# A four-layer graph network on one core: histogram over two engines, run sums in PSUM, a split set beside the gathers, an adding scatter, and blocks that end without a drain

## The chip, the cores and the metric

One core of one Trainium2 chip. The metric is the device time of one launch in microseconds; the median of three runs of the kernel before is 6623.97 (6621.54 to 6624.39). A profiled execution of the same kernel gives the rows below.

## The reference

50,000 nodes with 256 features in float32 (x), 50,000 edges as src and dst (dst is sorted, src is random) with one weight each. Four layers, each of the form x = layernorm(x + layer(x)):

```
gin:  h = segment_sum(x[dst], src) + x;   layer = (h @ W1 + b1) @ W2 + b2
gcn:  two convolutions with self loops,   segment_sum((h W)[src] / sqrt(deg deg), dst)
hop:  concat(x, A x, A A x) @ W + b,      A x = segment_sum(weight * x[dst], src)
gat:  per node a softmax over 4 heads of left[src] + right[dst], times x[dst] @ W, summed over the heads
```

## The kernel before

Everything is tiled by 128 partitions with T = 392 columns each; item p*T + t lies in partition p, column t. One tile is one column (128 rows of 256 floats). Loops run over NG = 49 groups of G = 8 tiles with rings of R = 4 buffers (run_groups, L52). Each stage is a block with one hand-written program for each engine (gpsimd = POOL, vector = DVE, scalar = ACT, tensor = PE, sync = SP), ordered by semaphores; the order of the work of an engine is the order in its program. A block ends when all engines have met; semaphores are then given back behind one more barrier (L117 to L119). The stages in order:

- constants (L182); then for the key src: split (L272), histogram (L396), place (L415), sorted_tables (L618).
- split: DVE fills tables, SP loads key, next key, other end (and the weight) in three pieces each (L324 to L327), DVE then turns keys into floats and into key = hi*392 + lo (L308 to L313).
- histogram: per tile of keys DVE builds two one-hots by comparing an iota with hi and lo (hot_tile, L337), PE adds their product into one PSUM bank (count_group, L345), so that bank[hi, lo] counts keys. prefix (L354) makes of it the running sums: "end", the row in which a node's run of sorted edges ends, or, for a node without edges, row NP = 50,176, which holds zeros; "present" is 1 where a node has edges.
- place: each record is scattered to its sorted row by POOL, 128 rows at a time (L600); it runs only where the keys are unsorted, so for src and not for dst.
- edge_phase (L675; gin_e, gcn1_e, gcn2_e): POOL gathers the 128 rows that the edges of a tile point to (L149), DVE adds each to the sum of the run so far (L743), SP stores groups of sums to `runs` (L764). Runs that cross from one partition into the next are mended at the end: PE makes the carry (L781), POOL gathers the rows to mend (L712), DVE adds (L752), POOL scatters them back (L714). Index copies for two groups ahead are made by DVE between its groups (copy_ahead, L89); POOL waits for them and for rows that DVE has used up.
- In gin_e the histogram of dst and the preparation of the weights run beside the gathers (`beside`, `prepare`): DVE makes one-hots between its sums, and PE and DVE stop at groups 1 and 3 for the weights' products, which wait for fourteen loads of SP.
- node_phase (L1042; gin_n, gcn1_n, gcn2_n, hop_n): POOL gathers each node's run sum by "end"; for the first three, from the fifth group on, in a form with a bounds check (L155) that leaves out rows of nodes without edges; DVE multiplies by present and adds x (L1282); PE transposes and multiplies; ACT and DVE normalise; SP loads and stores. hop_n gathers all rows in the plain form (L149).
- hop_phase (L787; hop1, hop2): gather, weigh by ACT into PSUM, run sum by DVE (L987), product by PE, the same mending at the end (L848 to L853).
- gat_phase (L1539): two gathers a tile.

```
def gather_present(e, out, table, index, rows):                 # L153
    return e.indirect_dma_start(..., bounds_check=rows - 1, oob_is_err=False)
...
e.wait_ge(wrote, 1)                                             # L711, end of POOL's program in edge_phase
gather(e, fixed[:, :], runs[:, :], tabs["fix_row"][:, 0:1]).then_inc(fix_got, 16)
e.wait_ge(fix_sum, 1)
e.indirect_dma_start(out=runs[:, :], out_offset=..., in_=fixed[:, :], in_offset=None).then_inc(fix_put, 16)
e.wait_ge(fix_put, 16)
```

Of the kernel before, what the change touches and what calls it, by code (L numbers as in the profile page):

```python
# [30 lines left out]
G = 8  # L31
# [76 lines left out]
def semaphores(nc, ctx, name):  # L108


    taken = []

    def sem(n):
        taken.append(nc.alloc_semaphore(f"{name}_{n}"))
        return taken[-1]

    def give_back():  # L117
        nc.clear_and_free_semaphores(taken)
        nc.all_engine_barrier()  # L119

    ctx.callback(give_back)
    return sem
# [59 lines left out]
def constants(nc, c, runs, tables):  # L182

    s = c.s
    with ExitStack() as ctx:
# [9 lines left out]
        block = ctx.enter_context(nc.Block())  # L195
# [42 lines left out]
class EdgeSort:  # L238
# [32 lines left out]

    def split(self, key_dram, other_dram, weight_dram=None, key_kept=None, other_kept=None):  # L272

        nc, c, s, sem = self.nc, self.c, self.s, self.sem
        T = s.T
        key_i, other_i, next_i, falls, key_f = self.key_i, self.other_i, self.next_i, self.falls, self.key_f
        hi, lo, tmp, rec = self.hi, self.lo, self.tmp, self.rec
        own, loaded, link = sem("own"), sem("loaded"), sem("link")
        with nc.Block() as block:
            @block.vector  # L280
            def _(e):
                n = [0]

                def then(ins):

                    n[0] += 1
                    ins.then_inc(link, 1)
                    e.wait_ge(link, n[0])


                e.tensor_copy(key_i[:, :], c.node_f[:, :])
                e.memset(rec[:, :, :], 0.0)
                e.memset(tmp[:, :], 0.0)
                e.tensor_scalar(next_i[:, :], c.node_f[:, :], 1.0, None, ALU.add)
                then(e.memset(other_i[:, :], 0))
                e.sem_inc(own, 1)
                e.wait_ge(loaded, 16 * (12 if weight_dram is not None else 9))

                then(e.tensor_tensor(out=lo[:, :], in0=key_i[:, :], in1=next_i[:, :], op=ALU.is_gt))
                then(e.tensor_reduce(out=falls[:, :], in_=lo[:, :], axis=AX.X, op=ALU.add))  # L300
                e.tensor_copy(key_f[:, :], key_i[:, :]).then_inc(link, 1)
                n[0] += 1
                then(e.tensor_copy(rec[:, :, 1], other_i[:, :]))
                then(e.tensor_copy(rec[:, :, 2], tmp[:, :]))
                if key_kept is not None:
                    e.tensor_copy(key_kept[:, 0:T], key_i[:, :])
                    e.tensor_copy(other_kept[:, 0:T], other_i[:, :])
                then(e.tensor_scalar(tmp[:, :], key_f[:, :], (T - 1) / 2, 1.0 / T,  # L308
                                     ALU.subtract, ALU.mult))
                then(e.tensor_scalar(hi[:, :], tmp[:, :], ROUND, ROUND, ALU.add, ALU.subtract))  # L310
                e.scalar_tensor_tensor(out=lo[:, :], in0=hi[:, :], scalar=-float(T), in1=key_f[:, :],
                                       op0=ALU.mult, op1=ALU.add)
                e.tensor_copy(rec[:, :, 0], key_f[:, :])  # L313

            @block.sync
            def _(e):
                e.wait_ge(own, 1)
                pieces = [(key_dram, key_i, 0), (key_dram, next_i, 1), (other_dram, other_i, 0)]
                if weight_dram is not None:
                    pieces.append((weight_dram, tmp, 0))  # L320
                cut = (P - 1) * T
                for src, dst, ahead in pieces:
                    body = src[ahead:cut + ahead].rearrange("(p t) -> p t", t=T)
                    e.dma_start(dst[0:112, :], body[0:112, :]).then_inc(loaded, 16)  # L324
                    e.dma_start(dst[112:127, :], body[112:127, :]).then_inc(loaded, 16)
                    e.dma_start(dst[127:128, 0:s.last - ahead],
                                src[cut + ahead:s.N].rearrange("(a t) -> a t", a=1)).then_inc(loaded, 16)  # L327
# [26 lines left out]
    def prefix(self, e):  # L354
# [11 lines left out]
        e.wait_ge(self.counted, T)  # L366
        then(e.tensor_copy(count[1][:, :], self.hist_ps[:, 0:T]))
# [17 lines left out]
        then(e.tensor_scalar(tabs["present"][:, :], count[1][:, :], 1.0, None, ALU.min))  # L385
# [10 lines left out]
    def histogram(self):  # L396

        s = self.s
        with self.nc.Block() as block:
            @block.vector  # L400
            def _(e):
                def body(g, b):
                    self.hot_group(e, g, b)
                    for t in range(G):
                        self.hot_tile(e, g, b, t)

                run_groups(e, s, body)
                self.prefix(e)

            @block.tensor  # L410
            def _(e):
                run_groups(e, s, lambda g, b: self.count_group(e, g, b))
                self.totals(e)

    def place(self):  # L415
# [27 lines left out]
        with nc.If(unsorted > 0), nc.Block() as block:  # L443
# [166 lines left out]
        with nc.Else(), nc.Block() as block:  # L610
# [7 lines left out]
def sorted_tables(nc, c, name, rec_dram, tabs):  # L618
# [3 lines left out]
    with ExitStack() as ctx:  # L622
# [9 lines left out]
        with nc.Block() as block:  # L632
# [1240 lines left out]
```

## Time and profile before

| | us |
|---|---|
| median of the runs | 6623.97 |
| the profiled execution | 6625.22 |
| its span, first to last instruction | 6623.4 |
| POOL busy | 4597.4 (69%) |
| DVE busy | 4367.4 (66%) |
| PE busy | 4222.5 (64%) |
| ACT busy | 3074.2 (46%) |

No engine is busy all the time, so the shares of the whole span say little; the stages differ in what limits them, and busy time is read stage by stage. A group of instructions stands in one row with its busy time, the mean of one, and the idle time of its engine just before them with what ended it; "issue" is idle time in which the engine waited for nothing that the profile shows. An indirect DMA's time on POOL is that of its issue; the data land later. Rows of a queue (POOLq and the like) are the instructions of an engine's sequencer, DRAIN among them, which do not count as busy. The span of matmuls includes their pipeline, so several overlap.

### The profile page before, as it was taken

The page shows a single profiled execution, that of the slowest core. Times are in us where ns is not written, and L with a number is a line of the kernel's source. Part 1 is how long each engine was busy: PE and PEld are TensorE (multiplying, and loading weights), DVE is VectorE, ACT ScalarE, POOL GpSimd, SP SyncE. Part 2 cuts the span into 40 slices and gives each one's busy share as a digit, 9 for nine tenths or more (in the row PEclk, how much of TensorE's full clock was granted, in tenths as well). Part 3 has the DMA queues.
Part 4 walks back from the last instruction along what each step waited for, and adds up shares of the span by engine and source line. Part 5 has one row for each costly group of instructions (what it writes and reads, how often), then busy time and mean ns, then how long its engine had stood idle before and what let it go on. Part 6 is the DMA issues. An engine that isn't in the chain of part 4 may idle for free. (4 is left out here: it accounts for less than half of the span.)

```text
span 6623.4 us, 105007 instructions
## 1 busy us (share of the span) xinstructions
PE 4222.5 (64%) x19699; PEld 2996.7 (45%) x19699; DVE 4367.4 (66%) x14710; ACT 3074.2 (46%) x8088; POOL 4597.4 (69%) x4727
## 2 busy tenths in 40 slices
PE   7888333399910058840028887997998887666665
PEld 2444100077710046630015555776776776444443
DVE  9999566599944433334348886665665776677776
ACT  0788100066610035520018886554665666555555
POOL 0577677577767767767766665776776776777775
PEclk7999655599955579975569999998999999888787
DMA  0000366599956677766668887998998998445544
GB/s 5 2 2 2 111 202 202 177 246 256 257 194 205 208 234 251 253 204 209 205 214 308 312 306 262 320 318 282 319 317 252 307 312 282 137 154 160 162 155 136
DMA packets 398460, 1397.47 MB, mean 211 GB/s; under 512 B 113530, under 2 KB 173249, under 8 KB 291720
## 3 DMA queue, kind: packets, MB, share of 16 engines
q1 hardware_dynamic: 184616, 936.43, 39.4%
q0 software_dynamic: 213728, 459.79, 25.7%
q8 instruction: 37, 0.61, 0.0%
q14 instruction: 79, 0.65, 0.0%
HBM read 884.03 MB, written 570.66 MB: 220 GB/s over the span
## 5 line engine op out<-in xcount | busy, mean ns | idle before, releaser
L1235 ACT ACTIVATE gcn_n_hT<-gcn_n_hT_ps 128x256 f32<-128x256 f32 x784 | 300.1, 383 | 1404.9 <-PE gcn_n_hT_ps L1173 1403.7
L149 POOL DMA_INDIRECT gcn_e_rows<-z,gcn_e_index x784 | 756.7, 965 | 281.3 <-issue 224.2
L155 POOL DMA_INDIRECT gcn_n_A<-runs,gcn_n_index x720 | 736.4, 1023 | 282.6 <-issue 200.1
L899 PE MATMUL hop_e_out_ps<-w_hop,hop_e_hT 128*128 128x260 f32 x3136 | 836.3, 390 | 0.0
L1186 PE MATMUL gcn_n_out_ps<-w_gcn,gcn_n_hT 128*128 128x256 f32 x3136 | 813.0, 382 | 0.0
L743 DVE SCALAR_TENSOR_TENSOR gcn_e_run<-gcn_e_run,gcn_e_flag,gcn_e_rows 128x256 f32<-128x256 f32 x784 | 382.0, 487 | 594.4 <-DMA gcn_e_rows<-z,gcn_e_index 574.6
L781 PE MATMUL gcn_e_carry<-gcn_e_run,dst_fix 128*128 128x256 f32 x4 | 2.4, 715 | 1020.8 <-DVE gcn_e_run L743 1020.8
L600 POOL DMA_INDIRECT sorted_src<-src_rec_now,src_pos_now x392 | 378.2, 965 | 331.9 <-DVE src_pos_now L467 221.3
L1282 DVE SCALAR_TENSOR_TENSOR gcn_n_h<-gcn_n_A,gcn_n_factor,gcn_n_X 128x256 f32<-128x256 f32 x784 | 358.5, 479 | 356.9 <-DMA gcn_n_A<-runs,gcn_n_index 321.8
L899 PEld LDWEIGHTS hop_e_out_ps<-w_hop,hop_e_hT 128*128 128x128 f32 x3136 | 540.6, 192 | 67.5 <-ACT hop_e_hT L931 11.1
L1186 PEld LDWEIGHTS gcn_n_out_ps<-w_gcn,gcn_n_hT 128*128 128x128 f32 x3136 | 539.0, 192 | 41.9
L1629 PE MATMUL gat_out_ps<-w_gat,gat_hT 128*128 128x260 f32 x1568 | 529.6, 471 | 1.5 <-ACT gat_XT L1657 1.2
L149 POOL DMA_INDIRECT gin_e_rows<-in_x,gin_e_index x392 | 394.8, 1007 | 153.2 <-issue 118.2
L149 POOL DMA_INDIRECT hop_e_rows<-x,hop_e_index x392 | 370.6, 945 | 160.2 <-issue 111.8
L149 POOL DMA_INDIRECT gat_A<-x,gat_index x392 | 370.5, 945 | 150.4 <-issue 118.6
L1173 PE MATMUL gcn_n_hT_ps<-ident,gcn_n_h 128*128 128x128 f32 x1568 | 322.1, 288 | 234.6 <-DVE gcn_n_h L1282 227.4
L781 PEld LDWEIGHTS gcn_e_carry<-gcn_e_run,dst_fix 128*128 128x128 f32 x4 | 1.0, 312 | 1021.6 <-DVE gcn_e_run L743 1021.6
L149 POOL DMA_INDIRECT hop_n_A<-hops,hop_n_index x392 | 370.7, 946 | 129.3 <-issue 114.6
L149 POOL DMA_INDIRECT hop_e_rows<-runs,hop_e_index x392 | 370.6, 945 | 127.7 <-issue 107.8
L149 POOL DMA_INDIRECT gat_L<-scores,gat_index x392 | 369.9, 944 | 119.4 <-issue 117.5
L155 POOL DMA_INDIRECT gin_n_A<-runs,gin_n_index x360 | 373.9, 1039 | 109.8 <-issue 96.9
L1640 PE MATMUL gat_hT_ps<-ident,gat_A 128*128 128x128 f32 x784 | 195.7, 340 | 388.0 <-DMA gat_L<-scores,gat_index 387.9
(338 smaller groups left out, 12397.6 us busy)
## 6 DMA issues: line engine op xcount, KB each, us to landing
runs<-gcn_e_run SPq DMA_DIRECT2D x98, 1024.0 KB
gcn_n_X<-z SPq DMA_DIRECT2D x98, 1024.0 KB
x<-gcn_n_O SPq DMA_DIRECT2D x49, 1040.0 KB
hop<-hop_e_made SPq DMA_DIRECT2D x49, 1040.0 KB
hop_e_first_made<-hop SPq DMA_DIRECT2D x49, 1040.0 KB
hops<-hop_e_made SPq DMA_DIRECT2D x49, 1040.0 KB
hop_n_X<-x SPq DMA_DIRECT2D x49, 1040.0 KB
runs<-gin_e_run SPq DMA_DIRECT2D x49, 1024.0 KB, 4.2
```

Source lines behind the costliest of these rows:

```text
L149: return e.indirect_dma_start(out=out, out_offset=None, in_=table, in_offset=bass.IndirectOffsetOnAxis(ap=index, axis=0))
L155: return e.indirect_dma_start(out=out, out_offset=None, in_=table, in_offset=bass.IndirectOffsetOnAxis(ap=index, axis=0), bounds_check=row ...
L600: e.indirect_dma_start(out=rec_dram[:, :], out_offset=bass.IndirectOffsetOnAxis(ap=pos_now[b][:, t:t + 1], axis=0), in_=rec_now[b][:, t, : ...
L743: e.scalar_tensor_tensor(out=run[b][:, t, :], in0=before, scalar=flag[b][:, t:t + 1], in1=rows[b][:, t, :], op0=ALU.mult, op1=ALU.add).the ...
L781: e.matmul(carry_ps[:, 0:D], tabs["fix"][:, :], run[(NG - 1) % R][:, G - 1, :], start=True, stop=True).then_inc(carried, 1)
L899: last = e.matmul(out_ps[o][:, 0:WIDE], hT[t % RINGS][:, k, :], weight[:, k, :], start=(k == 0), stop=(k == KC - 1))
L1173: last = e.transpose(hT_ps[o][:, k, :], src[:, k * P:(k + 1) * P], c.ident[:, :])
L1186: last = e.matmul(dst, hT[o][:, k, :], weight[:, k, :], start=(k == 0 and bias is None), stop=(k == KC - 1))
L1235: e.activation(hT[o][:, :, :], hT_ps[o][:, 0:KC, :], ACT.Copy).then_inc(copied, 1)
L1282: e.scalar_tensor_tensor(out=h[t % 4][:, :], in0=A[b][:, t, :], scalar=factor[b][:, 2, t:t + 1], in1=X[b][:, t, :], op0=ALU.mult, op1=ALU. ...
L1629: last = e.matmul(out_ps[t % 2][:, 0:WIDE], hT[t % 2][:, k, :], weight[:, k, :], start=(k == 0), stop=(k == KC - 1))
L1640: last = e.transpose(hT_ps[t % 2][:, k, :], A[b][:, t, k * P:(k + 1) * P], c.ident[:, :])
```

## The change

All blocks end without GpSimd's drain and the barriers are of semaphores alone. The source histogram's left factor is no one-hot but Sign(column - hi + 0.5), made by ACT; the bank then holds signed sums, and one matmul with a matrix of differences (`differ`) turns them into counts. split is cut into a DVE part and an SP part; for dst it runs at the head of gin_e instead of in a block of its own, and the fill of `rec` moves behind the signal to SP. In edge phases the run sums are written to PSUM and ACT copies them to SBUF; the last group is stored in four pieces. The mending scatters the carry with an add in the DMA, without gather and sum. gin_n and gcn1_n take the plain gather and a plain add; gcn2_n keeps the form with bounds.

```diff
     def give_back():
         nc.clear_and_free_semaphores(taken)
-        nc.all_engine_barrier()
+        nc.all_engine_barrier(sem_only=True)
...
-        with nc.Block() as block:
+        with nc.Block(no_gpsimd_drain=True) as block:
...
+    def split_vector(self, e, sems, weighted=False, key_kept=None, other_kept=None):
...
         e.tensor_copy(key_i[:, :], c.node_f[:, :])
-        e.memset(rec[:, :, :], 0.0)
         e.memset(tmp[:, :], 0.0)
         e.tensor_scalar(next_i[:, :], c.node_f[:, :], 1.0, None, ALU.add)
         then(e.memset(other_i[:, :], 0))
         e.sem_inc(own, 1)
+        then(e.memset(rec[:, :, :], 0.0))
         e.wait_ge(loaded, 16 * (12 if weighted else 9))
...
     def histogram(self):
...
+                e.tensor_tensor(out=differ[:, 1:P], in0=c.ident[:, 1:P], in1=c.ident[:, 0:P - 1],
+                                op=ALU.subtract).then_inc(differ_set, 1)
+                e.tensor_tensor(out=differ[:, 0:1], in0=c.ident[:, 0:1], in1=c.ident[:, P - 1:P],
+                                op=ALU.add).then_inc(differ_set, 1)
+                e.wait_ge(differ_set, 2)
+                e.tensor_scalar(differ[:, :], differ[:, :], 0.5, None, ALU.mult).then_inc(differ_set, 1)
+
+                def body(g, b):
+                    if not first(g):
+                        e.wait_ge(self.first_hot, (g - R + 1) * G)
+                        e.wait_ge(stepped, (g - R + 1) * G)
+                    e.tensor_scalar(self.lh[b][:, :, 2], cols(self.hi, g), -1.0, 0.5, ALU.mult, ALU.add)
+                    e.tensor_copy(self.lh[b][:, :, 1], cols(self.lo, g)).then_inc(self.lh_ready, 1)
+                    e.wait_ge(self.lh_ready, g + 1)
+                    for t in range(G):
+                        if later(g):
+                            e.wait_ge(self.counted, g * G + (t + 1 - G))
+                        e.tensor_scalar(self.hot_lo[t][:, :], c.iota_free[:, :], self.lh[b][:, t, 1:2], None,
+                                        ALU.is_equal).then_inc(self.first_hot, 1)
...
+                e.wait_ge(self.counted, T)
+                e.tensor_copy(self.count[0][:, :], self.hist_ps[:, 0:T]).then_inc(running, 1)
+                self.prefix(e, self.at_ps[1], differed)
+
+            @block.scalar
...
+                        e.activation(step[t][:, :], c.iota_free[:, 0:P], ACT.Sign,
+                                     bias=self.lh[b][:, t, 2:3]).then_inc(stepped, 1)
...
+                        e.matmul(self.hist_ps[:, 0:T], step[t][:, :], self.hot_lo[t][:, :],
...
+                e.matmul(self.at_ps[1][:, 0:T], differ[:, :], self.count[0][:, :], start=True, stop=True
+                         ).then_inc(differed, 1)
...
-def edge_phase(nc, c, name, table, tabs, runs, beside=None, prepare=None):
+def edge_phase(nc, c, name, table, tabs, runs, beside=None, prepare=None, beside_of=None):
...
+        RUNS, OPEN = 4, R * G - 1 if prepare else 0
+        run_ps = prepare[3] if prepare else [
+            ctx.enter_context(nc.psum_tensor(f"{name}_run_ps{t}", [P, 512], F32)) for t in range(RUNS)]
...
+                e.wait_ge(fix_sum, 1)
                 e.wait_ge(wrote, 1)
-                gather(e, fixed[:, :], runs[:, :], tabs["fix_row"][:, 0:1]).then_inc(fix_got, 16)
-                e.wait_ge(fix_sum, 1)
                 e.indirect_dma_start(out=runs[:, :],
                                      out_offset=bass.IndirectOffsetOnAxis(ap=tabs["fix_row"][:, 0:1], axis=0),
-                                     in_=fixed[:, :], in_offset=None).then_inc(fix_put, 16)
+                                     in_=fixed[:, :], in_offset=None, compute_op=ALU.add).then_inc(fix_put, 16)
...
                 def body(g, b):
                     copy_ahead(s, g, b, copies)
+                    if beside and isinstance(g, int) and g == 0:
+                        beside.split_vector(e, split_sems)
...
-                        before = run[b][:, t - 1, :] if t else run[(b - 1) % R][:, G - 1, :]
+                        before, out = run_ps[(t - 1) % RUNS][:, 0:D], run_ps[t % RUNS][:, 0:D]
+                        if isinstance(g, int) and g * G + t < OPEN:
+                            out = run[b][:, t, :]
...
+                        if not (isinstance(g, int) and g * G + t < OPEN + RUNS):
+                            e.wait_ge(copied, g * G + (t + 1 - RUNS))
-                        e.scalar_tensor_tensor(out=run[b][:, t, :], in0=before, scalar=flag[b][:, t:t + 1],
+                        e.scalar_tensor_tensor(out=out, in0=before, scalar=flag[b][:, t:t + 1],
...
-                e.wait_ge(fix_got, 16)
                 e.wait_ge(carried, 1)
-                e.tensor_tensor(out=fixed[:, :], in0=carry_ps[:, 0:D], in1=fixed[:, :], op=ALU.add
-                                ).then_inc(fix_sum, 1)
+                e.tensor_copy(fixed[:, :], carry_ps[:, 0:D]).then_inc(fix_sum, 1)
...
+            @block.scalar
...
+                    e.activation(run[b][:, t, :], run_ps[t % RUNS][:, 0:D], ACT.Copy).then_inc(copied, 1)
...
             @block.sync
             def _(e):
+                if beside:
+                    beside.split_sync(e, split_sems, *beside_of)
...
+                        for q in range(G // Q):
+                            e.wait_ge(copied, g * G + (q + 1) * Q)
+                            e.dma_start(view[:, g * G + q * Q:g * G + (q + 1) * Q, :],
+                                        run[b][:, q * Q:(q + 1) * Q, :]).then_inc(ended[q], 16)
...
-                        if first(g) or not summed_in:
+                        if first(g) or present is None:
                             ins = gather(e, A[b][:, t, :], runs[:, :], index[b][:, t:t + 1])
...
+                    if present is None:
+                        e.tensor_tensor(out=h[t % 4][:, :], in0=A[b][:, t, :], in1=X[b][:, t, :], op=ALU.add
+                                        ).then_inc(added, 1)
```

hop_phase's mending changes like that of edge_phase. In the edge phases PE's carry and SP's store wait for `copied` in place of `summed`. The calls of node_phase for gin_n and gcn1_n no longer pass `present`, and the table of src is dropped.

## Rows read from the trace of the kernel before

**Rows 1.** Stages: length, busy PE, PEld, DVE, ACT, POOL, clock, DMA share, GB/s

```profile
19.00:191.00 172.00, 147.76 (x391) 39.22 (x392) 166.27 (x880) 0.00 (x0) 0.00 (x0) 0.73 0.00 0
747.00:1262.00 515.00, 211.73 (x465) 53.22 (x465) 357.64 (x1397) 0.00 (x0) 394.78 (x392) 0.51 0.62 203
1304.00:1829.00 525.00, 479.99 (x2671) 384.00 (x2671) 477.37 (x1706) 330.75 (x798) 405.14 (x392) 0.98 0.93 253
5083.00:5575.00 492.00, 436.54 (x2265) 359.78 (x2266) 347.38 (x1304) 326.23 (x788) 370.70 (x392) 0.96 1.00 306
```

**Rows 2.** Gathers and scatters of POOL: groups, and gcn1_n's by tile

```profile
L149 POOL DMA_INDIRECT hop_e_rows<-x,hop_e_index x392 | 370.6, 945 | 160.2 <-issue 111.8 <-DVE hop_e_index L956 45.7 <-DVE hop_e_run L987 2.7
L149 POOL DMA_INDIRECT gcn_e_rows<-z,gcn_e_index x784 | 756.7, 965 | 281.3 <-issue 224.2 <-DVE gcn_e_index L726 43.1 <-DVE gcn_e_run L743 14.0
L149 POOL DMA_INDIRECT gin_e_rows<-in_x,gin_e_index x392 | 394.8, 1007 | 153.2 <-issue 118.2 <-DVE gin_e_index L726 34.0 <-DVE gin_e_run L743 0.9
L600 POOL DMA_INDIRECT sorted_src<-src_rec_now,src_pos_now x392 | 378.2, 965 | 331.9 <-DVE src_pos_now L467 221.3 <-issue 110.7
L155 POOL DMA_INDIRECT gcn_n_A<-runs,gcn_n_index x360: 994/998/1292, 2413.3 to 2890.5; - x180
```

**Rows 3.** Source histogram: its matmuls by tile; placement's first instructions and ACT's, timeline

```profile
L349 PE MATMUL src_hist<-src_hot_lo,src_hot_hi x392: 339/506/509, 19.5 to 191.0; 128*128 128x392 f16 x196
199.77 1.28 ACT L566 ACT_TABLE_LOAD   x1 [199.77 <-PEq L399]
199.95 1.67 PE L504 MATMUL src_hist<-src_offset,ident 128*128 128x392 f32 x2 [6.09 <-PEq L399]
200.34 0.78 DVE L489 TENSOR_SCALAR src_hot_lo<-iota_free,src_lh 128x392 f16<-128x392 f16 x3
402.85 0.39 ACT L566 ACTIVATE src_apart<-iota_free,src_lh 128x128 f16<-128x128 f16 x1
403.14 0.39 ACT L576 ACTIVATE src_hot_hi<-src_apart,onesT 128x128 f16<-128x128 f16 x1
```

**Rows 4.** End of gcn1_e, timeline; then the drains of POOL's queue by block

```profile
2355.84 0.34 SPq L764 DMA_DIRECT2D runs<-gcn_e_run  x1
2360.00 0.94 POOL L149 DMA_INDIRECT gcn_e_fixed<-runs,dst_fix_row  x1 [7.00 <-SPq L769]
2363.48 1.00 POOL L714 DMA_INDIRECT runs<-gcn_e_fixed,dst_fix_row  x1 [2.53 <-DVE gcn_e_fixed L752]
2371.72 1.31 SPq L1098 DMA_DIRECT2D gcn_n_X<-z  x3
L443 POOLq DRAIN  x1: 8547/8547/8547, 714.8 to 714.8; - x1
L698 POOLq DRAIN  x3: 4789/4794/4794, 1274.9 to 3418.0; - x3
L834 POOLq DRAIN  x2: 4793/4796/4798, 4556.3 to 5076.3; - x2
```

**Rows 5.** Split of dst and start of gin_e, timeline

```profile
733.26 0.36 DVE L291 CAST dst_key_i<-node_f 128x392 int32<-128x392 f32 x1 [0.70 <-PEq L119]
733.90 1.36 DVE L292 MEMSET dst_rec<- 128x1568 f32 x1 [0.27 <-issue]
746.33 0.27 DVE L721 MEMSET gin_e_run<- 128x256 f32 x1 [0.69 <-DVEq L279]
747.51 0.98 POOL L149 DMA_INDIRECT gin_e_rows<-in_x,gin_e_index  x1 [34.05 <-DVE gin_e_index L726]
```

**Rows 6.** Run sums of DVE by tile, gcn's and hop's

```profile
L743 DVE SCALAR_TENSOR_TENSOR gcn_e_run<-gcn_e_run,gcn_e_flag,gcn_e_rows x784: 483/485/551, 1860.5 to 3407.2; 128x256 f32<-128x256 f32 x196
L987 DVE SCALAR_TENSOR_TENSOR hop_e_run<-hop_e_run,hop_e_flag,hop_e_weighed_ps x392: 469/480/483, 4051.4 to 5059.8; 128x256 f32<-128x256 f32 x196
```

**Rows 7.** End of gin_e, timeline: the carry and the prefix's first instruction

```profile
1265.27 1.06 PE L781 MATMUL dst_at<-gin_e_run,src_fix 128*128 128x256 f32 x2
1271.89 0.56 DVE L367 COPY dst_count<-dst_hist 128x392 f32<-128x392 f32 x1
```

More of the change, by code:

```diff
@@ new lines, in split_vector @@
+        e.tensor_scalar(next_i[:, :], c.node_f[:, :], 1.0, None, ALU.add)
+        then(e.memset(other_i[:, :], 0))
+        e.sem_inc(own, 1)
+        then(e.memset(rec[:, :, :], 0.0))
+        e.wait_ge(loaded, 16 * (12 if weighted else 9))
+        then(e.tensor_tensor(out=lo[:, :], in0=key_i[:, :], in1=next_i[:, :], op=ALU.is_gt))
+        then(e.tensor_reduce(out=falls[:, :], in_=lo[:, :], axis=AX.X, op=ALU.add))
+        e.tensor_copy(key_f[:, :], key_i[:, :]).then_inc(link, 1)
+        n[0] += 1
@@ new lines, in split_vector, with split_sync @@
+        then(e.tensor_copy(rec[:, :, 0], key_f[:, :]))
+    def split_sync(self, e, sems, key_dram, other_dram, weight_dram=None):
+        s = self.s
+        T = s.T
+        own, loaded, _ = sems
+        e.wait_ge(own, 1)
+        pieces = [(key_dram, self.key_i, 0), (key_dram, self.next_i, 1), (other_dram, self.other_i, 0)]
+        if weight_dram is not None:
+            pieces.append((weight_dram, self.tmp, 0))
+        cut = (P - 1) * T
+        for src, dst, ahead in pieces:
+            body = src[ahead:cut + ahead].rearrange("(p t) -> p t", t=T)
+            e.dma_start(dst[0:112, :], body[0:112, :]).then_inc(loaded, 16)
+            e.dma_start(dst[112:127, :], body[112:127, :]).then_inc(loaded, 16)
+            e.dma_start(dst[127:128, 0:s.last - ahead],
+                        src[cut + ahead:s.N].rearrange("(a t) -> a t", a=1)).then_inc(loaded, 16)
@@ L293, in _ @@
[L293 to L301, printed above, removed]
@@ L311, in _ @@
-                e.scalar_tensor_tensor(out=lo[:, :], in0=hi[:, :], scalar=-float(T), in1=key_f[:, :],
-                                       op0=ALU.mult, op1=ALU.add)
-                e.tensor_copy(rec[:, :, 0], key_f[:, :])
+                self.split_vector(e, sems, weight_dram is not None, key_kept, other_kept)
             @block.sync
             def _(e):
-                e.wait_ge(own, 1)
-                pieces = [(key_dram, key_i, 0), (key_dram, next_i, 1), (other_dram, other_i, 0)]
@@ L319, in _ @@
[L319 to L327, printed above, removed]
+                self.split_sync(e, sems, key_dram, other_dram, weight_dram)
```

177 lines of the change are left out of this document (115 added, 62 removed).

## The prediction

> **What bounds the kernel now.** I first cut the span into its stages and read busy time by stage [rows 1]. In every phase that gathers rows, POOL is the engine without slack: it issues one indirect DMA per tile of 128 rows, 392 a phase, and its busy time plus the 0.30 us that "issue" leaves before each gather (118 us for the 392 of gin_e [rows 2]) fills the stage: in gin_n 405 and 118 us against 525. PE, DVE and ACT are below that, closest in gin_n (PE 480 of 525). So a phase costs 392 times the POOL period plus a tail in which POOL waits. The second view is therefore the gathers' groups, with the mean of one behind the busy time [rows 2]: the plain gather takes 945 ns beside the hop's run sums, so its period is 1.25 us, but 965 in gcn1_e and gcn2_e and 1007 in gin_e; with bounds it is 1034 in gin_n (405 us over 392). The third view is the key histogram, which has no DMA [rows 3]; the fourth the ends of phases, where all engines wait on a chain through POOL and where the queue's drains can be read by block [rows 4].
>
> **Histogram of the source keys.** Before, DVE makes both one-hots of a tile and the 392 matmuls run from 19.5 to 191.0, 0.437 us a tile [rows 3]. After, DVE makes one (three take 0.78, so 0.23 each, 2.1 us a group of eight with the two copies ahead), ACT makes the step matrix by Sign with a bias column. The nearest row is ACT's Square of the same shape: 0.39 long, and the next starts 0.29 later. PE shows 339 ns at 2.4 GHz and 506 at 1.2; the difference of 167 is half of 392 columns, so 0.33 us a matmul at the low level, 0.16 at the high one; the granted mean was 0.73 [rows 1]. ACT sets 0.29 at the high level, PE at least 0.33 at the low one. Bounds 0.29 (114 us) and, with a weight load of 0.10 uncovered (39.2 us over 392 [rows 1]), 0.43 (169 us). I take 0.31, midway between ACT's 0.29 and PE's 0.33, since both levels were granted here: 122 us against 172, minus 50. The new start costs about 1 (a table load of 1.3 ahead of the first Sign, part of it beside three small DVE operations), the final difference matmul 1.7 at the cold price of L504 plus a copy of 0.6, and the dropped "present" table saves 0.4. Net **-47** (bounds -55 and 0).
>
> **Source split and placement.** The memset of rec, 1.4 us (its twin stands in [rows 5]), moves behind the signal that lets SP load: -1.4. Placement's POOL waits for its last scatters and then, from 714.8, drains for 8.5 us [rows 4] while all others wait at the block's end: -8.5 (bounds 0 to -8.5).
>
> **Destination split inside gin_e.** Its block begins at 733.3, gin_e's at 746.3, and POOL's first gather is 1.2 us into that phase [rows 5]. After, the index copies still come first, so POOL starts 13 earlier. On DVE, behind the split's wait for its nine loads queue group 0's sums, the later index copies and both weight preparations; on SP the split's DMAs go ahead of fourteen weight loads, which the preparations on PE and DVE wait for. POOL has three groups' indices at once: 24 gathers, 30 us, before it needs the fourth group's, while the split holds DVE for the 13 us of its old block at most. I charge 1 for an index copy that comes late once. **-12** (bounds -13 and 0, where POOL waits out all that DVE has taken on).
>
> **Run sums in PSUM.** The sum then reads one SBUF operand instead of two; hop's sum reads PSUM and takes 480 ns (median), the SBUF form 485 [rows 6], so DVE pays nothing that shows; ACT, idle in gin_e [rows 1] and without work in the other two, copies each tile back, and a ring of four banks covers that; were a copy late, DVE would hold back its next sums and index copies, and POOL with them. What changes is POOL: 965 against 945 ns, and the sums are the only large DVE work there. 19 x 784 = **-14.9**. In gin_e the stretch is 61 ns, from sums and one-hots together; the one-hots stay. Ends: 19 ns as in gcn (7.6 us) and all 61 (24). Placement runs 1.25 one-hots a tile beside sums fed from PSUM, and its scatters take 965: at most 20 for those, 30 for two, leaving 31: **-12**. The Trainium skill, SBUF — State Buffer, "Who interferes with whom", says that VectorE work with two SBUF inputs contends only with a GpSimd operation that reads SBUF, and infers that writing DMA descriptors is not held up by it; by that rule the two terms of this part would be 0 and the sum 27 us smaller. The 965 against 945 speaks against it here.
>
> **Plain gathers in gin_n and gcn1_n.** The bounded form has a median of 998 [rows 2], the plain one 945 to 946. 52 x 360 x 2 = **-37** if the stretch above the median stays (36 ns in gin_n, 31 in gcn1_n, whose 360 starts span 477.2 us); the add loses its scalar but keeps two SBUF inputs, so I leave it. Bounds: 0 (something else sets the pace) and -62 (no stretch). Rows that no edge ends at are then fetched from the zero row: 253 GB/s in 525 us is 133 MB, less twice 51.4 for loads and stores leaves 30 of 51.4 MB, so 42% of the rows are new traffic, some 21,000 a phase. The cover is POOL's own period, since DVE takes a tile's rows some tiles after POOL asked for them: hop_n gathers by the same index, so 42% from one row, at 306 GB/s and 946 ns (371 us over 392). Without that cover DVE waits for landings, and PE, ACT and the stores behind it.
>
> **Ends of phases.** In gcn1_e [rows 4] the last store is issued at 2355.84, POOL gathers the fix rows at 2360.00, scatters at 2363.48, and SP starts the next phase at 2371.72; of that the drain is 4.8. Storing a quarter at the end saves about 1 net of ACT's copy (bounds 0 to -2); scattering with an add drops gather and sum, 3.5; the add's extra read of HBM is charged 0.5 (0 to 2.5, a whole landing); the drain goes, 4.8. 8.8 twice: **-17.6**. hop1 and hop2 keep their stores: 7.7 twice, **-15.5**. In gin_e the drain, 1274.9 to 1279.7, lies beside DVE's prefix, which sets the end and began only after the fix sum, at 1271.9; now it follows the carry matmul, which ended at 1266.3 [rows 7], and a copy of 0.5: **-5**. In node phases POOL is done a pipeline's length before DVE, ACT and SP, so the drain there has cover: 0. What is late next at these ends is the store's landing. Semaphore-only barriers: 0, as a boundary without a late drain leaves only 0.70 us idle in all [rows 5].
>
> **Sum:** 47 + 9.9 + 12 + 14.9 + 12 + 37 + 17.6 + 15.5 + 5 = 171, against the profiled execution's own 6625.2 (span 6623.4, 1.8 around it), which stands 1.25 above the median of the three runs: 6454 there, **6453 us** for the median.
>
> **Rivals.**
> *The drain is not saved but moved.* What POOL finishes in it may be owed by the next indirect DMA. For: no boundary here lacks it, and 8.5 and 4.8 come after the DMAs have landed. Against: nothing follows that needs it. Placement, gcn and hop lose 8.5 + 9.6 + 9.6: 6481. Chance 0.12.
> *The two node phases keep their length.* gin_n's DMA share is already 0.93 at 253 GB/s, its loads being in three pieces, and PE, 480 of 525, has little left. Against: hop_n at 306 GB/s, paced by POOL. 37 lost: 6490. Chance 0.14.
> *PE sets the histogram at 1.2 GHz*, 0.39 a tile: 31 lost, 6484. For: the low level was granted about half of the time. Against: with both levels granted the pace is the forecast's, and the 0.39 needs the low one and part of the weight loads in the open. Chance 0.10.
> *The sums do not stretch the gathers.* The other DVE work of gcn1_e, the small copies of flags and indices, would, and the one-hots in gin_e; all of it stays, so 14.9 + 12 are lost: 6480. Against: hop has such copies too, at 945 ns. Chance 0.05. It is what the rule of the Trainium skill, SBUF — State Buffer, leads to.
> *Slower.* The zero row: 42% of each gather then reads one 1 KB row in HBM, and if these reads queue, landing sets the pace of gin_n and gcn1_n. The kernel turns slower once that eats the 134 us left without the plain-gather gain: over 43,000 reads, 3.1 ns each; at 4 ns 172 us, 6662. Against: hop_n reads one row as often and is not longer than 1.255 us a tile (492 us). Chance 0.03.
>
> **Numbers.** The forecast has 0.56; its own range is 6430 to 6475 (histogram and gin_e between their bounds). The rivals on the faster side end at 6490; with the low bounds of histogram (10), gin_e (12) and some of the stretch (10) the range reaches from 6420 to 6500. About 0.2% (13 us) is what a measurement tells from no change: faster 0.95, same 0.02, slower 0.03.
>
> **What would show it.** Right: matmuls of the source histogram over some 122 us; gathers of gcn1_e and gcn2_e at 946 ns, of gin_e near 976, of gin_n and gcn1_n near 980 and all of the plain form; gin_e's first gather 1 to 2 us after the sorted tables; scatter to next phase 3 to 4 us instead of 8.2. Wrong: a first gather after a boundary that is some us late or long, node phases that still need 520 us, DVE waiting on landings in gin_n, or PE at 1.2 GHz and without gaps in the histogram.

## The result, and the profile after

The changed kernel takes 6523.87 us (median of four, 6513.29 to 6531.2) against 6622.76 for the kernel before: a ratio of 0.985, 95% interval 0.9833 to 0.9867. The forecast was 6453, range 6420 to 6500. So the kernel became faster by 99 us where 171 were forecast, and the time lies outside the range. The profiled execution took 6522.42 (span 6520.7).

Stages of the changed kernel: length, busy PE, PEld, DVE, ACT, POOL, granted clock, DMA share, GB/s. They are the source histogram, placement, gin_e's gathers, gin_n's gathers, gcn1_e, gcn1_n as far as gcn2_e's first gather, and hop_n's gathers:

```profile
20.00:134.00 114.00, 110.60 (x391) 37.41 (x390) 103.65 (x483) 113.41 (x389) 0.00 (x0) 1.00 0.00 0
160.00:690.00 530.00, 445.83 (x1905) 246.00 (x1903) 440.71 (x2234) 414.72 (x1326) 374.98 (x391) 0.93 0.03 3
702.00:1204.00 502.00, 212.20 (x465) 53.28 (x465) 364.44 (x1406) 136.40 (x356) 382.79 (x392) 0.51 0.64 209
1243.00:1756.00 513.00, 472.92 (x2622) 383.20 (x2622) 447.79 (x1627) 324.46 (x783) 382.10 (x392) 0.97 0.99 287
1792.00:2282.00 490.00, 0.00 (x0) 0.00 (x0) 201.40 (x483) 148.27 (x387) 370.35 (x392) 0.50 0.63 207
2296.00:2841.00 545.00, 454.34 (x2352) 358.77 (x2352) 160.11 (x492) 293.41 (x784) 379.40 (x393) 0.98 0.94 283
4987.00:5476.00 489.00, 436.97 (x2277) 360.48 (x2278) 348.60 (x1308) 327.78 (x793) 369.76 (x391) 0.97 1.00 309
```

Against [rows 1], the histogram has shrunk from 172 us to 114 with PE at its full clock, and gin_e's gathers from 515 to 502. But gin_n's 525 became only 513, at a DMA share of 0.99. (The DMA share is the mean busy share of the 16 DMA engines.) Placement, which the change does not touch but for the drain at its end, takes 530; before, its 392 scatters ran from 216.03 to 712.50, so 496.5.

The gathers' groups, to be read beside [rows 2]:

```profile
L149 POOL DMA_INDIRECT gcn_e_rows<-z,gcn_e_index x784 | 740.7, 945 | 304.8 <-issue 226.5 <-DVE gcn_e_index L801 66.7 <-DVE gcn_e_run_ps L824 11.6
L149 POOL DMA_INDIRECT gin_e_rows<-in_x,gin_e_index x392 | 383.0, 977 | 131.7 <-issue 107.9 <-DVE gin_e_index L801 20.7 <-DVE prep_turn_ps L824 2.4
L149 POOL DMA_INDIRECT gin_n_A<-runs,gin_n_index x392 | 383.0, 977 | 160.1 <-issue 111.0 <-DVE gin_n_index L1371 43.9 <-DVE gin_n_h L1394 5.2
L666 POOL DMA_INDIRECT sorted_src<-src_rec_now,src_pos_now x392 | 376.2, 960 | 309.8 <-DVE src_pos_now L533 194.6 <-issue 115.3
```

The means are near those forecast: 945 in the gcn edge phases (946), 977 in gin_e (near 976), 977 in gin_n (near 980), 968 in gcn1_n (near 980; 379.40 us over 392 in its window above). So one gather became as cheap as forecast, and yet two phases did not get shorter by it.

All times between first and last starts of POOL's gathers and scatters, before and after, against the terms of the forecast:

| stretch | before | after | change | forecast |
|---|---|---|---|---|
| start to placement's first scatter | 216.0 | 158.5 | -57.5 | -48.4 |
| placement's scatters | 496.5 | 529.9 | **+33.4** | 0 |
| last scatter to gin_e's first gather | 35.0 | 13.4 | -21.6 | -20.5 |
| gin_e's gathers | 512.9 | 501.3 | -11.6 | -12 |
| gin_e's last gather to gin_n's first | 43.7 | 39.6 | -4.1 | -5 |
| gin_n's first gather to gcn1_e's first | 552.3 | 549.8 | **-2.5** | -18.7 |
| gathers of gcn1_e and gcn2_e | 992.7 | 976.9 | -15.8 | -14.9 |
| ends of gcn1_e and gcn2_e | 41.7 | 29.1 | -12.6 | -17.6 |
| gcn1_n's first gather to gcn2_e's first | 533.9 | 545.3 | **+11.4** | -18.7 |
| ends of hop1 and hop2 | 58.9 | 42.8 | -16.1 | -15.5 |
| all else | 3139.8 | 3134.1 | -5.7 | 0 |

Three rows (placement, gin_n, gcn1_n) carry the miss: 33.4 + 16.2 + 30.1 = 79.7 us, of which 11 came back elsewhere. In the two node phases the stretch from first to last gather did shrink, from 523.3 to 513.0 in gin_n and from 517.8 to 513.5 in gcn1_n; what follows the last gather grew, from 28.9 to 36.8 and from 16.2 to 31.8. POOL is done earlier, but the work behind it lags further.

**Placement.** DVE in the changed kernel at one turn of placement's loop (start, us, operation, and in brackets the idle time before it; lines between are left out at the dots):

```profile
438.08 0.08 DVE L526 DVE_READ_ACCUMULATOR src_picked<-src_at,src_hot_lo 128x1 f32 x1
441.05 0.17 DVE L540 COPY src_lh<-src_hi 128x8 f32 x1 [2.88 <-issue]
...
441.78 0.46 DVE L555 TENSOR_SCALAR src_hot_lo<-iota_free,src_lh 128x392 f16<-128x392 f16 x1 [0.21 <-DVE src_rec_now L543]
443.50 0.35 DVE L520 SCALAR_TENSOR_TENSOR src_same_key<-src_key,src_lh,before 128x128 f32<-128x128 f32 x1 [1.26 <-issue]
```

DVE stands still for 2.88 us at the branch back and for 1.26 a few instructions later, and the page of the profile knows no releaser ("issue"). PE, which stood idle for 4.76, then runs at its low level (a 128x392 f16 matmul takes 0.54 at 446.68, and took 0.33 at 438.69), and POOL waits 4.46 for its positions at 451.7. This comes about every 44 us, once in 32 tiles: the ten turns of the loop. The DMA queues in this stretch, first of the changed kernel, then of the kernel before (packets, MB, share):

```profile
q14 instruction: 109, 0.89, 0.6%
```

```profile
q14 instruction: 8, 0.07, 0.0%
```

A packet is 8 KB (0.89 MB over 109). In the trace of the changed kernel they come about ten to a turn. So the kernel before fetches the code of this stretch once, the changed one again at each turn.

**gin_n.** What its DVE waits for beside the gathers, in the changed kernel and in the kernel before (us in total, times, longest):

```profile
DVE gin_n_h L1394 <- DMA gin_n_X<-in_x: 29.0, 33, 3.5
```

```profile
DVE gin_n_h L1282 <- DMA gin_n_X<-in_x: 0.6, 2, 0.3
```

These are the loads of x, which come in three pieces; for its gathered rows DVE waits 18.8 us, before 30.2.

**gcn1_n.** Who waits in it, in the changed kernel, and its DMA queues (q1 carries SP's loads and stores, q0 POOL's gathers):

```profile
DVE gcn_n_h L1394 <- DMA gcn_n_A<-runs,gcn_n_index: 349.1, 170, 9.9
POOL gcn_n_A L149 <- DVE gcn_n_index L1371: 25.6, 22, 4.3
```

```profile
q1 hardware_dynamic: 14097, 102.64, 50.1%
q0 software_dynamic: 18816, 51.41, 44.1%
```

The same of the kernel before:

```profile
DVE gcn_n_h L1282 <- DMA gcn_n_A<-runs,gcn_n_index: 306.8, 89, 9.8
q0 software_dynamic: 18816, 30.53, 19.5%
```

DVE waits for landings (170 times, before 89), POOL for index copies, which stand behind those waits in DVE's program. The gathers' queue holds the DMA engines for 44.1% of the phase, before for 19.5%.

**End of gcn1_e**, to be read beside [rows 4]:

```profile
2280.88 0.94 POOL L149 DMA_INDIRECT gcn_e_rows<-z,gcn_e_index  x1 [0.30 <-issue]
2289.59 1.63 POOL L786 DMA_INDIRECT runs<-gcn_e_fixed,dst_fix_row  x1 [7.77 <-SPq L881]
2294.51 1.98 SPq L1207 DMA_DIRECT2D gcn_n_X<-z  x4
```

The scatter now starts 4.9 us ahead of the next phase, not 8.2 (3 to 4 were forecast); it takes 1.63 us in the adding form instead of 1.00, and it starts 8.7 after the last gather, where 8.2 and 3.5 stood before.

### The profile page after: what moved, and what is told of

Same layout as the page of the kernel before. It is cut to its first block and busy times, and to the rows that moved or that the text cites. A ratio compares the mean times of both kernels' runs of the same rounds, so it can differ in the third digit from the quotient of the medians.

```text
span 6520.7 us, 108210 instructions
## 1 busy us (share of the span) xinstructions
PE 4213.1 (65%) x19701; PEld 3004.1 (46%) x19701; DVE 4261.2 (65%) x14223; ACT 3627.1 (56%) x9625; POOL 4526.4 (69%) x4722
## 5 line engine op out<-in xcount | busy, mean ns | idle before, releaser
L149 POOL DMA_INDIRECT gcn_e_rows<-z,gcn_e_index x784 | 740.7, 945 | 304.8 <-issue 226.5
L824 DVE SCALAR_TENSOR_TENSOR gcn_e_run_ps<-gcn_e_run_ps,gcn_e_flag,gcn_e_rows 128x256 f32<-128x256 f32 x784 | 386.4, 493 | 576.1 <-DMA gcn_e_rows<-z,gcn_e_index 546.7
L841 ACT ACTIVATE gcn_e_run<-gcn_e_run_ps 128x256 f32<-128x256 f32 x784 | 300.2, 383 | 701.6 <-DVE gcn_e_run_ps L824 655.1
L1295 PEld LDWEIGHTS gcn_n_out_ps<-w_gcn,gcn_n_hT 128*128 128x128 f32 x3136 | 538.8, 192 | 41.1
L1745 PE MATMUL gat_out_ps<-w_gat,gat_hT 128*128 128x260 f32 x1568 | 529.9, 472 | 0.2
L149 POOL DMA_INDIRECT gcn_n_A<-runs,gcn_n_index x424 | 410.7, 969 | 152.8 <-issue 118.6
L155 POOL DMA_INDIRECT gcn_n_A<-runs,gcn_n_index x360 | 369.7, 1027 | 172.3 <-issue 91.1
```

Of the source, the lines that this page charges most:

```text
L149: return e.indirect_dma_start(out=out, out_offset=None, in_=table, in_offset=bass.IndirectOffsetOnAxis(ap=index, axis=0))
L155: return e.indirect_dma_start(out=out, out_offset=None, in_=table, in_offset=bass.IndirectOffsetOnAxis(ap=index, axis=0), bounds_check=row ...
L824: e.scalar_tensor_tensor(out=out, in0=before, scalar=flag[b][:, t:t + 1], in1=rows[b][:, t, :], op0=ALU.mult, op1=ALU.add).then_inc(summed, 1)
L841: e.activation(run[b][:, t, :], run_ps[t % RUNS][:, 0:D], ACT.Copy).then_inc(copied, 1)
L1295: last = e.matmul(dst, hT[o][:, k, :], weight[:, k, :], start=(k == 0 and bias is None), stop=(k == KC - 1))
L1745: last = e.matmul(out_ps[t % 2][:, 0:WIDE], hT[t % 2][:, k, :], weight[:, k, :], start=(k == 0), stop=(k == KC - 1))
```

## The experiments

The chip differs from call to call, and with it the lengths: the changed kernel's gcn1_n took 545.3 us in the first measurement and 530.5 in another. So totals are compared within a call, and stretches by their own length.

**First call: where the code lies, and the rows without an edge.** e1_pad puts memsets into DVE's program ahead of placement:

```
+        if weighted:
+            for k in range(96):
+                e.memset(key_f[:, k:k + 1], 0.0)
         then(e.memset(rec[:, :, :], 0.0))
```

> The changed kernel with 96 memsets of one column on DVE while the source split waits for its loads; they do nothing but stand in DVE's code ahead of placement, which lies 96 instructions further on. Theory 'code position': placement's loop on DVE is fetched anew at each of its turns because of where it now lies; then the 391 periods of its scatters go from 530 us back to 497 (its length in the kernel before), the ten gaps of 4 to 5 us between scatters go, the instruction queue's packets in that stretch fall from 109 to about 8, and the time falls by 32 to 36, to about 6489. Rival 'placement itself was slowed' (by the histogram's last work, the barriers or PE's clock ahead of it): the gaps and the 530 us stay, time within 3 us of the changed kernel's.

e8_before_pad does the same, 196 times, in the kernel before.

> The kernel before with 196 memsets of one column on DVE while the source split waits for its loads, nothing else: placement's loop on DVE then lies, modulo 256 instructions, where it lies in the changed kernel. Theory 'code position': the ten gaps appear in the kernel before, placement's scatters go from 497 to about 530 us, the instruction queue's packets in that stretch from 8 to some 109, time up by 30 to 38 (at most 4 of it the memsets), to about 6656. Rival 'placement itself was slowed by the change': 497 us stay and the time rises by at most 4.

Placement's scatters in e1_pad, then in e8_before_pad (duration ns min/median/max, first and last start):

```profile
L669 POOL DMA_INDIRECT sorted_src<-src_rec_now,src_pos_now x392: 956/962/1153, 159.0 to 671.9; - x196
```

```profile
L603 POOL DMA_INDIRECT sorted_src<-src_rec_now,src_pos_now x392: 954/958/1148, 217.9 to 747.9; - x196
DVE src_lh L477 <- issue: 25.6, 10, 2.7
DVE src_same_key L457 <- issue: 12.8, 10, 1.4
```

The kernel before, moved by 196 instructions, shows both stalls, ten times each, and 530.0 us; it became slower by 39.7 (6646.01 against 6606.3). That alone puts the loss down to the place of the code. e1_pad missed its number: 512.9, not 497. Of its two stalls the second is gone from its place (in three turns one of 1.3 to 1.7 us comes some 6 us later), the one at the branch back stays (25.6 us over ten), and the packets stay at 109. In e8_before_pad, where only DVE's code moved, they are 60, so about five per turn; that the changed kernel's other five are ACT's is an inference from this, as no run moved ACT alone.

e2_bounds restores the bounded gathers and the scaled add in gin_n and gcn1_n:

```
-                   tables=by_dst)
+                   tables=by_dst, present=by_dst["present"])
```

> The changed kernel with the bounds-checked gather and the scaled add back in gin_n and gcn1_n, rows that no edge ends at being skipped again. Theory 'landing sets the pace' (the zero row's reads fill the DMA engines): gcn1_n, 545 us from its first gather to gcn2_e's, goes back to about 534, and gin_n, 550, to 550 to 553, so the time falls by some 8 to 11. DVE's waits for gcn1_n's rows fall from 349 to about 307 us. Rival 'POOL still sets the pace' of both phases: the bounded gathers cost 18 us each and the time rises by some 25 to 37.

Measured on that chip: gcn1_n 534.9 (e1_pad, with plain gathers, 532.0), gin_n 551.9 (547.6). Neither number came: in these profiled executions the bounded form costs 3 and 4 us, not 18 each, so POOL does not set the pace of the plain form alone; but plain gathers did not lengthen gcn1_n here either. The medians give the form more: e2_bounds took 6513.09, e1_pad 6475.81, and of the 37.3 between them placement has 18.7, which leaves 18.6 for both phases together, half of the forecast.

e3_spread gives each partition a zero row of its own for the destination order:

```
-            e.dma_start(runs[s.NP:s.NP + 1, :], c.zero_row[0:1, :]).then_inc(zero_put, 16)
+            e.dma_start(runs[s.NP:s.NP + P, :], c.zero_row[:, :]).then_inc(zero_put, 16)
...
-        then(e.tensor_scalar(prod[:, :], count[0][:, :], -1.0, float(s.NP + 1), ALU.mult, ALU.add))
-        then(e.tensor_tensor(out=prod[:, :], in0=prod[:, :], in1=tmp[:, :], op=ALU.mult))
+        if "present" in tabs:
+            then(e.tensor_scalar(prod[:, :], count[0][:, :], -1.0, self.c.iota_part[:, 0:1], ALU.mult, ALU.add))
+        else:
+            then(e.tensor_scalar(prod[:, :], count[0][:, :], -1.0, 0.0, ALU.mult, ALU.add))
+        then(e.scalar_tensor_tensor(out=prod[:, :], in0=prod[:, :], scalar=float(s.NP + 1), in1=tmp[:, :],
+                                    op0=ALU.add, op1=ALU.mult))
```

> The changed kernel with 128 zero rows in place of one for the destination tables: a node without an edge points to the zero row of its own partition, so that gcn1_n reads the same bytes, but no row more often than some 160 times a phase; gin_n keeps its one row. Theory 'one hot row': the 20,000 reads of one row queue; gcn1_n falls from 545 to between 508 (392 periods of 1.25 and the tail of 17) and 525, time lower by 20 to 37. Theory 'bytes alone' (the DMA engines are full at some 290 GB/s): gcn1_n stays within 4 us of 545 and so does the time.

gcn1_n in e3_spread, its window and its DMA queues:

```profile
2304.00:2820.00 516.00, 441.39 (x2352) 367.16 (x2352) 164.23 (x492) 293.97 (x784) 381.37 (x392) 0.97 0.84 299
q1 hardware_dynamic: 14101, 102.68, 53.6%
q0 software_dynamic: 18816, 51.41, 29.9%
```

516 us instead of 532 on the same chip. The same 51.41 MB hold the engines for 29.9% instead of 44.1 (43.4 in e1_pad), and the DMA share falls to 0.84. What changed is which row is read, not the bytes.

**Second call: both mends.** e5_after is the changed kernel unaltered. e6_pad30 moves both loops: 30 memsets on DVE as above, and on ACT, idle in the source split:

```
+            @block.scalar
+            def _(e):
+                for k in range(40 if weight_dram is not None else 0):
+                    e.sem_inc(spare, 1)
```

> The changed kernel itself, unaltered, beside the three others of this call. Both theories: placement's scatters over some 530 us with ten gaps, gcn1_n 532 to 545 us from its first gather to the next phase's; time lower than before by 80 to 115.

> The changed kernel with 30 memsets of one column on DVE and 40 semaphore increments on ACT during the source split. The 96 of e1_pad ended only the second of two stalls at each turn of placement's loop (at its 13th to 16th instruction), not the one at the branch back, and the instruction queue's packets stayed at 109, against 60 in e8_before_pad, so that ACT's loop, which lies 117 instructions further on than in the kernel before, is fetched anew too. Theory 'code position': 30 and 40 put both loops a little behind the start of a piece of 8 KB (the size of one packet), the rest of a turn fits, placement takes 497 us, packets fall from 109 to 8 to 12, and the time is 32 to 36 below e5_after's. Rival 'any shift leaves one of the two stalls': placement stays at 512 or above.

Placement's scatters in e6_pad30, and its instruction queue in that stretch:

```profile
L675 POOL DMA_INDIRECT sorted_src<-src_rec_now,src_pos_now x392: 954/958/1148, 158.6 to 655.3; - x196
q14 instruction: 8, 0.07, 0.0%
```

496.7 us and 8 packets, as in the kernel before; the two shifts were not tried apart. e5_after took 6509.95, e6_pad30 6472.36: 37.6 less, of which placement has 34.2.

e7_spread_both spreads the rows for the source order too, and e9_best joins both mends.

> The changed kernel with 128 zero rows for both orders, so that gin_n's absent rows are spread too (and hop_n's bias row stands 128 times). Theory 'one hot row': gcn1_n 516 as in e3_spread, and gin_n, 547 to 550 until now, falls to 520 to 535 (its PE alone is busy 495); hop_n, which POOL paces at 1.25 us a tile, stays at 490. Time below e5_after's by 30 to 55. Rival 'gin_n is held by PE or by its loads in three pieces': gin_n stays above 543, time below by 15 to 30, all of it from gcn1_n.

> Both mends together: the shifts of e6_pad30 and the spread rows of e7_spread_both. If they are independent, their gains add: 60 to 90 below e5_after, with placement at 497, gcn1_n at 516 and gin_n as in e7_spread_both. If the spread tables move code so that placement stalls again, only the rows' gain is left.

e7_spread_both took 6486.04, 23.9 less than e5_after: gcn1_n 516.3 against 530.5, but gin_n 543.4 against 544.1. The rival has it: one row is not what holds gin_n. There the gathers' queue keeps its share too, 36.7% against 36.8; in hop_n, which reads by the same index, it falls from 41.2 to 30.4%, and the gathers take 490.0 us either way. e9_best took 6454.41, 55.5 less than e5_after, a ratio of 0.9748 (0.9732 to 0.9764) to the kernel before; with placement at 497.8 and gcn1_n at 515.5 it is the fastest version seen, though it falls short of the 60 to 90 expected.

**Third call: the terms that came out right, and gin_n.** e10_drain puts the drains back (`nc.Block()`, `all_engine_barrier()`).

> The changed kernel with GpSimd's drain back at the end of every block and the barriers with drains, as before the change. Theory 'the drain is saved': from placement's last scatter to gin_e's first gather 13.5 us become 22; the fix's add to the next phase's first gather, 6.0, becomes 10.8 after gcn1_e, gcn2_e, hop1 and hop2; gin_e's end grows by 0 to 4.8; time up by 28 to 33 against the changed kernel. Rival 'the drain was only moved' (what POOL finishes in it is owed by the first gather of the next phase or hides under the add's landing): these stretches grow by less than 2 us each, time by at most 8.

POOL and SP in e10_drain, behind placement and behind gcn1_e:

```profile
689.93 0.96 POOL L666 DMA_INDIRECT sorted_src<-src_rec_now,src_pos_now  x1 [0.30 <-issue]
711.94 1.00 POOL L149 DMA_INDIRECT gin_e_rows<-in_x,gin_e_index  x1 [21.05 <-DVE gin_e_index L801]
...
2304.62 1.63 POOL L786 DMA_INDIRECT runs<-gcn_e_fixed,dst_fix_row  x1 [7.50 <-SPq L881]
2315.75 0.98 POOL L149 DMA_INDIRECT gcn_n_A<-runs,gcn_n_index  x1 [9.51 <-DVE gcn_n_index L1371]
```

22.0 us instead of 13.5; 11.1 instead of 6.0, and 10.8, 11.0 and 10.8 behind gcn2_e, hop1 and hop2; gin_e's end grew by 1.7. Together 29.8, drains and barriers in one; POOL's drains themselves take 8.55 us behind placement and 4.72 behind each of the other four, 27.4 in all. The drain was saved, not moved. e10_drain is 75.9 faster than the kernel before, the changed kernel 98.9 and 110.6 in its two measurements.

e11_dose adds one operation on DVE per tile in the two gcn edge phases:

```
+                        if name != "gin_e":
+                            e.tensor_tensor(out=extra[:, :], in0=c.onesT[:, 0:D] if name == "gcn1_e" else before,
+                                            in1=rows[b][:, t, :], op=ALU.add)
```

> The changed kernel with one more add on DVE per tile in the two gcn edge phases, its result unused: in gcn1_e from two operands in SBUF (the tile's rows and a constant tile), in gcn2_e from one in PSUM (the sum before) and one in SBUF. DVE has room for it (some 350 of 490 us). Theory 'two SBUF operands stretch the gathers': gcn1_e's gathers go from 946 to between 960 and 970 ns on average and its 391 periods from 490 to between 495 and 500 us; gcn2_e's stay at 946 to 949 ns and 490 us. The rule of the Trainium skill, SBUF — State Buffer, 'Who interferes with whom', as its inference on descriptor writing goes: both phases stay at 946 to 949 ns. Rival 'any DVE work on the rows': both are stretched alike.

gcn1_e (both operands in SBUF) and gcn2_e (one in PSUM) in e11_dose:

```profile
1795.00:2294.00 499.00, 0.00 (x0) 0.00 (x0) 332.45 (x871) 148.70 (x387) 379.50 (x392) 0.50 0.60 203
2825.00:3314.00 489.00, 0.00 (x0) 0.00 (x0) 329.62 (x871) 148.64 (x387) 369.61 (x391) 0.50 0.61 207
```

DVE is as busy in one as in the other, 332 and 330 us; POOL's 392 gathers take 379.5 us against 369.6 for 391, so 968 and 945 ns. It is the second operand in SBUF, and neither DVE's load nor a second look at the rows.

The same run holds an exception for gcn1_n, which it does not alter: one zero row, and yet it is short.

```profile
2309.00:2825.00 516.00, 445.38 (x2352) 361.88 (x2352) 160.32 (x492) 293.96 (x784) 379.55 (x392) 0.98 0.96 299
q0 software_dynamic: 18816, 51.41, 43.5%
```

e10_drain, of the same call and with one row as well, has 526.4.

e12_gin_one_piece and e13_gin_no_bias start from e7_spread_both; the first calls gin_n with `tiled(runs)` for `a["x"]` and without `ragged=1`, so it adds other rows than the reference does; the second calls it without `bias=` and leaves the bias out.

> The kernel of e7_spread_both with gin_n's loads of eight tiles in one piece instead of three: it loads the rows of the run sums in place of x (the same bytes, from a tensor with padded rows), so the first layer's sum is of other rows. Theory 'loads in pieces fill the DMA engines': the hardware queue's share in gin_n, 59%, falls to 52 to 55, the DMA share from 0.96 to under 0.9, and gin_n from 543 us to 510 to 530. Rival 'PE': gin_n stays above 538.

> The kernel of e7_spread_both without gin_n's bias matmul (392 of its matmuls, the layer's bias is left out). Theory 'PE holds gin_n' (490 of 543 us busy): gin_n falls by 15 or more, to 528 or less. Rival 'its loads in three pieces hold it': gin_n stays at 540 to 545 and PE's busy time alone falls.

gin_n in e12_gin_one_piece, its window and its queues:

```profile
1250.00:1775.00 525.00, 489.80 (x2744) 396.26 (x2744) 470.98 (x1717) 346.41 (x833) 380.25 (x392) 0.97 0.82 294
q1 hardware_dynamic: 14112, 102.77, 52.5%
q0 software_dynamic: 18816, 51.41, 29.4%
```

524.8 us instead of 543.4, with PE as busy as before (489.8 against 490.5), and DVE waits for no load. The share of the queue of loads and stores is 52.5%, where e7_spread_both has 59.3 for the same bytes, and the DMA share 0.82 instead of 0.96. Without the bias matmul gin_n took 538.8, between what the theory and the rival expected: PE is worth some 5 us at most, as much as gin_n differs between calls (544.1 to 549.8 with PE's work unchanged); the loads are worth 19. The loads in e12 come from another tensor as well as in one piece; the two were not tried apart.

## Why the prediction missed, step by step

- **Plain gathers: wrong, in both phases, for two reasons.** The step put -37 on POOL's period, with a cover "since DVE takes a tile's rows some tiles after POOL asked for them". POOL's gathers did become cheaper, but POOL no longer sets the pace alone; the cover was what failed. It also took 42% of the rows as new in both phases; the gathers' queue of the kernel before moved 30.53 of 51.41 MB in gcn1_n (41% new) and 34.32 in gin_n (33%).
- **In gcn1_n** the reads of one zero row are part of it. With 128 rows it took 515.5 to 516.5 us in all five runs, at a DMA share of 0.83 to 0.84; on the first call's chip that is the 18.7 us forecast (534.9 to 516.2). With one row the share is 0.94 to 0.96 in all six runs, and the phase took 545.3, 532.0, 530.5, 529.0, 526.4 and, in e11_dose, 516.2. So one row loads the engines more every time, but why that cost 29 us in one run and nothing in another stays open. The rival "slower" had this mechanism and its price wrong in size: the loss of 11.4 + 18.7 over some 20,000 reads is 1.5 ns each in the profiled execution and 0.7 in e5_after, below the 3.1 from which it would have made the kernel slower. hop_n, the evidence it was rejected on, does read one row without loss, but it is a phase with another mix of transfers.
- **In gin_n** the rival "the two node phases keep their length" was right, by the row it named: a DMA share of 0.93 at 253 GB/s [rows 1], its loads in three pieces. With the new rows the share is 0.96 from the first gather to the next phase's, and it is the loads that come late. Chance given: 0.14.
- **Placement: a term that was not in the sum.** The text costed the drain and the memset there and took the 496 us of scatters as untouched, since its operations are. Its place in the code is not: +33.4 us, shown both ways (e8_before_pad +33.6, e6_pad30 -34.2). No view of the kernel before could price this for a kernel not built; what it could have shown is that the loops of DVE and ACT there are long, and that a bound for their refetching belonged in the range.
- **Histogram: mechanism right, size off.** -57.5 with the memset against -48.4. The 0.31 us a tile, taken midway between ACT's 0.29 and PE's 0.33 at the low level, measured 0.29: ACT is busy 113.4 of 114.0 us, and PE was granted its high level throughout (1.00 against 0.73 before), so that its 128x392 matmul took 327 ns with its pipeline, before 506. The pace came out at the step's lower bound (114 us).
- **Run sums in PSUM: right.** -15.8 and -11.6 against -14.9 and -12. The Trainium skill, SBUF — State Buffer, "Who interferes with whom", infers that writing descriptors is not held up by a second SBUF operand; e11_dose shows 968 against 945 ns by that operand alone, and the measurement decides for these gathers. The gather also takes its indices from SBUF; whether that read or the writing is held up no run here separates.
- **Destination split, drains, gin_e's end: right to about 1 us each.** -21.6 and -4.1 against -20.5 and -5; e10_drain prices the drains behind placement, gcn and hop at 28.1 against 27.7. The rival "moved" falls. gin_e's drain, put at 0, is worth 1.7, which leaves 2.4 of its end's gain for the fix sum and gather.
- **Ends of the gcn phases: right in kind, -12.6 against -17.6.** Two terms were too good. From the scatter to the next gather it was 9.3 us before; with the add and the drain (e10_drain) it is 11.1, so the add costs 1.9 where 0.5 was charged. And the scatter waits for the store's landing as the gather did, 8.7 us behind the last gather against 8.2 before, so the quarter store, charged at -1, brought nothing.

The range failed by placement. The losses of gin_n and gcn1_n together are 46 us, more than the 37 of their rival as gcn1_n grew, but they alone would have left the time inside: 6523.9 less placement's 33.4 is 6490.5. Those 33 us had no place in the range.

## What to carry to other kernels

When an engine paces a phase, look at the next resource in the same row before crediting a faster instruction, and at who waits for what: gin_n stood at 0.93 of the DMA engines and gained 2.5 of 18.7 us. The share alone does not decide: hop_n, at 1.00, keeps POOL's pace. Skipped rows are traffic saved. Rows that stand for "nothing" had better not be one row; one per partition costs a few lines and made gcn1_n 14 to 16 us shorter within two calls, though gin_n and hop_n gained nothing. After any edit, compare the instruction queue's packets stretch by stretch: a long hardware loop that moved in the code can lose tens of microseconds in a stage that nobody touched, and a few instructions ahead of it win them back.

## What the hardware showed that was not expected

- A loop can be fetched anew at every turn, depending on where its code lies: some five packets of 8 KB per turn with DVE's code moved (60 in e8_before_pad), ten in the changed kernel (109), none in the kernel before and in e6_pad30 (8 in all), 2.5 to 2.9 us of DVE at the branch and 1.2 to 1.4 a little later, and PE's low level behind it (mean clock 0.93 in placement, 0.98 without the stalls). The Trainium skill, Runtime: NRT & Kernel Launch, "Instruction fetch mechanics", says that most engines hold 32 KiB of instructions, refilled in blocks of 16 KiB, and that a taken branch out of that window forces a fetch. The trace agrees on the branch; its packets are of 8 KB.
- In gcn1_n the same bytes in the same packets took 44% of the DMA engines' time with some 40% of the rows read from one address, and 30% spread over 128 rows; in hop_n 41 and 30%. In gin_n, where loads in three pieces share the engines, it made no difference (37%).
- gin_n's loads and stores took 59% of the engines' time with the loads split into 112, 15 and 1 partitions, and 52.5% with loads in one piece from another tensor; its gathers' share fell with them, from 36.7 to 29.4%.
